# Bias row, degree root and clear moved into the expert loop of layer 0, and the gate of layer 1 taken in six parts inside its loop

### Which function is being tuned?

```python
xn = _layernorm(x)
x = x + L0_gnn(xn, src, dst, edge_weight, ...) + L0_mix(xn, ...)
x = x + L0_ffn(_layernorm(x), ...)      # one routing for all nodes, 2 of 8 experts
xn = _layernorm(x)
x = x + L1_gnn(xn, edge_index, ...) + L1_mix(xn, ...)
x = x + L1_ffn(_layernorm(x), ...)      # 2 of 16 experts for each node

def L0_ffn(x):
    logits = mean(x, axis=nodes) @ Wr + br
    ...                                 # softmax, capacity, softmax, top 2
    h = gelu(x @ W1[e] + b1[e]);  y = h @ W2[e] + b2[e]
    return _layer_norm(sum_e w[e] * y + x, gamma, beta)

def L1_gnn(x):
    deg = segment_sum(ones, dst); dinv = rsqrt(deg)
    agg = segment_sum(dinv[src] * dinv[dst] * x[src], dst)
    return gelu(agg @ W1 + b1) @ W2 + b2

def L1_ffn(x):
    gate_logits = x @ gate_w + gate_b
    topk_vals, topk_idx = top_k(gate_logits, 2)
    ...
```

### Which lines change?

The clear of ACC moves behind GpSimd's beta adds. The degree root on ScalarE comes after the GELUs of chunk 0. The f0 loop of TensorE is written out, and the matmul of the bias row stands ahead of the second expert's up matmuls of chunk 0. VectorE frees the down banks ahead of the diagonal, and waits for the bias add chunk by chunk. In layer 1 the norm, turn and gate go by six parts, the last of one tile, and the gate's bias and the two largest are taken by part inside the loop. In both loops VectorE waits, ahead of the window add, for its own earlier reads of ACC.

```diff
+PARTS1 = ((0, 5), (5, 10), (10, 15), (15, 20), (20, 24), (24, 25))
+NPART1 = len(PARTS1)
-ROWS = [max(UP[i * U + U - 1] + 2, MIX[U - 1] + 1) for i in range(NI)]
-TURN = [ROWS[o // U] + 2 + o % U // 2 for o in range(T)]
-STEPS = TURN[T - 1] + 2
+ROWS = [max(UP[hi - 1] + 2, MIX[U - 1] + 1) for lo, hi in PARTS1]
+TURN = [ROWS[PART1[o]] + 2 + (o - PARTS1[PART1[o]][0]) // 2 for o in range(T)]
+CHOOSE = [TURN[hi - 1] + 2 for lo, hi in PARTS1]
+STEPS = CHOOSE[-1]
@@ GpSimd
             stage_end(pool, 1)
-            nc.gpsimd.memset(ACC[:, 0:KD, :], 0.0)
             pool.wait_ge(S("f0_brow"), 2)
...
                 nc.gpsimd.tensor_tensor(xx, xx, gb0[:, 1:2, :].to_broadcast((P, U, D)), ALU.add)\
                     .then_inc(S("x_beta"), 1)
+            nc.gpsimd.memset(ACC[:, 0:KD, :], 0.0)
             stage_end(pool, 2)
@@ ScalarE
-            root_of(fn, dinvc[:, :])
             nc.scalar.sem_inc(S("f0_upfree"), 4)
...
             for c in range(NCH):
                 f0_up(c)
+                if c == 0:
+                    root_of(fn, dinvc[:, :])
@@ TensorE
-            pe.wait_ge(S("f0_brow"), 1)
-            nc.tensor.matmul(PS[:, 2, 0:D], ones[0:1, :], f0row_[0:1, 2 * D:3 * D], start=True, stop=True)\
-                .then_inc(S("route_mm"), 1)
-            with pe.Fori(0, NCH) as c:
+            for c in range(NCH):
                 for e in range(TOPK):
+                    if (c, e) == (0, 1):
+                        pe.wait_ge(S("f0_brow"), 1)
+                        nc.tensor.matmul(PS[:, 2, 0:D], ones[0:1, :], f0row_[0:1, 2 * D:3 * D], start=True, stop=True)\
+                            .then_inc(S("route_mm"), 1)
@@ VectorE, loop of layer 0
                 if g < GR:
+                    fed = sum(N0[o] - 1 < g for o in range(T))
+                    if fed > 0:
+                        v.wait_ge(S("n0_u"), fed)
                     add_window(v, 0, g)
@@ VectorE, f0
             nc.vector.tensor_copy(f0row_[:, 0:D], PS[:, 2, 0:D]).then_inc(S("f0_brow"), 1)
+            v.wait_ge(S("f0_brow"), 2)
+            nc.vector.sem_inc(S("f0_dfree"), U)
...
-            nc.vector.sem_inc(S("f0_dfree"), U)
             v.wait_ge(S("w_f0n"), 32)
-            v.wait_ge(S("x_beta"), NI)
             for c in range(NCH):
+                v.wait_ge(S("x_beta"), c + 1)
@@ VectorE, loop of layer 1
+            def choose(i):
+                lo, hi = PARTS1[i]
+                if lo == 0:
+                    v.wait_ge(S("w_gate"), 32)
+                v.wait_ge(S("f1_gated"), hi)
+                ch(nc.vector.tensor_tensor(lg[:, T - hi:T - lo, :], v3(PS[:, 1, (T - hi) * E1:(T - lo) * E1], E1),
+                                           by_expert(grow_, hi - lo), ALU.add))
+                for t in range(T - hi, T - lo):
+                    ins = nc.vector.max(out=top[:, t, :], in_=lg[:, t, :])
+                ch(ins)
+                for t in range(T - hi, T - lo):
+                    ins = nc.vector.max_index(out=topi[:, t, :], in_max=top[:, t, :], in_values=lg[:, t, :])
+                ch(ins)
...
+                    if CHOOSE[i] == g:
+                        choose(i)
                 if g < GR:
+                    scaled = sum(UP[o] - 1 < g for o in range(T))
+                    if scaled > 0:
+                        v.wait_ge(S("g1_agg"), scaled)
                     add_window(v, 1, g)
...
-            v.wait_ge(S("f1_gated"), T)
+            choose(NPART1 - 1)
-            ch(nc.vector.tensor_tensor(lg, v3(PS[:, 1, 0:T * E1], E1), by_expert(grow_), ALU.add))
-            for t in range(T):
-                ins = nc.vector.max(out=top[:, t, :], in_=lg[:, t, :])
-            ch(ins)
-            for t in range(T):
-                ins = nc.vector.max_index(out=topi[:, t, :], in_max=top[:, t, :], in_values=lg[:, t, :])
-            ch(ins)
```

More of the change, by code:

```diff
@@ L75 @@
 EVENTS = len(EVENT)
-ROWS = [max(UP[i * U + U - 1] + 2, MIX[U - 1] + 1) for i in range(NI)]
-TURN = [ROWS[o // U] + 2 + o % U // 2 for o in range(T)]
-STEPS = TURN[T - 1] + 2
+PARTS1 = ((0, 5), (5, 10), (10, 15), (15, 20), (20, 24), (24, 25))
+NPART1 = len(PARTS1)
+PART1 = [next(p for p, (lo, hi) in enumerate(PARTS1) if lo <= o < hi) for o in range(T)]
+ROWS = [max(UP[hi - 1] + 2, MIX[U - 1] + 1) for lo, hi in PARTS1]
+TURN = [ROWS[PART1[o]] + 2 + (o - PARTS1[PART1[o]][0]) // 2 for o in range(T)]
+CHOOSE = [TURN[hi - 1] + 2 for lo, hi in PARTS1]
+STEPS = CHOOSE[-1]
 BIG = 16384.0
@@ L536, in pair_end, with rows_by_act, rows_by_dve @@
         def pair_end(o):
-            return min(o // U * U + o % U // 2 * 2 + 2, o // U * U + U)
+            lo, hi = PARTS1[PART1[o]]
+            return min(lo + (o - lo) // 2 * 2 + 2, hi)
+        def rows_by_act(n):
+            return sum(min(hi - lo, LNS) for lo, hi in PARTS1 if hi <= n)
+        def rows_by_dve(n):
+            return sum(max(hi - lo - LNS, 0) for lo, hi in PARTS1 if hi <= n)
         def mixed_rows(bank):
@@ L560, in turned @@
         def turned(o):
-            return v3(PS[:, 0, o % U % 2 * D:(o % U % 2 + 1) * D], P)
+            lo, hi = PARTS1[PART1[o]]
+            return v3(PS[:, 0, (o - lo) % 2 * D:((o - lo) % 2 + 1) * D], P)
         def up_pe(pe, s, c, weights, rhs, at0, units):
@@ L700, in store_rows @@
             def store_rows(i):
-                sp.wait_ge(S("f1_mb"), (i + 1) * (U - LNS))
-                sp.wait_ge(S("f1_mb_act"), (i + 1) * LNS)
+                sp.wait_ge(S("f1_mb"), rows_by_dve((i + 1) * U))
+                sp.wait_ge(S("f1_mb_act"), rows_by_act((i + 1) * U))
                 at = slice((NI - 1 - i) * U, (NI - i) * U)
@@ L788, in _ @@
             read_rows(pool, 1, xs_dram)
-            pool.wait_ge(S("ln_scale"), 2 * NI + NPART + NCH)
+            pool.wait_ge(S("ln_scale"), NI + NPART + NCH + NPART1)
             nc.gpsimd.iota(mine, pattern=[[1, TOPK], [TOPK * P, T]], base=1, channel_multiplier=TOPK,
@@ L795, in _ @@
                 xx = X[:, (NI - 1 - i) * U:(NI - i) * U, :]
-                pool.wait_ge(S("f1_mb"), (i + 1) * (U - LNS))
-                pool.wait_ge(S("f1_mb_act"), (i + 1) * LNS)
+                pool.wait_ge(S("f1_mb"), rows_by_dve((i + 1) * U))
+                pool.wait_ge(S("f1_mb_act"), rows_by_act((i + 1) * U))
                 nc.gpsimd.tensor_tensor(xx, xx, betab.rearrange("p (a d) -> p a d", a=1).to_broadcast((P, U, D)),
@@ L1062, in _ @@
                         gelu(o)
-                for i in range(NI):
+                for i, (lo, hi) in enumerate(PARTS1):
                     if ROWS[i] == g:
-                        at = slice((NI - 1 - i) * U, (NI - i) * U)
+                        at = slice(T - hi, T - lo)
                         act.wait_ge(S("ln_var"), NI + NPART + NCH + i + 1)
@@ L1069, in _ @@
                         act.wait_ge(S("ln_scale"), NI + NPART + NCH + i + 1)
-                        for o in range(i * U, i * U + LNS):
+                        for o in range(lo, min(lo + LNS, hi)):
                             t = tile_at(o)
@@ L1102, in _ @@
                 at = slice(i * U, (i + 1) * U)
-                act.wait_ge(S("ln_var"), 2 * NI + NPART + NCH + i + 1)
+                act.wait_ge(S("ln_var"), NI + NPART + NCH + NPART1 + i + 1)
                 nc.scalar.activation(rs[:, at], rs[:, at], ACT.Sqrt).then_inc(S("ln_root"), 1)
-                act.wait_ge(S("ln_scale"), 2 * NI + NPART + NCH + i + 1)
+                act.wait_ge(S("ln_scale"), NI + NPART + NCH + NPART1 + i + 1)
                 for t in range(i * U, (i + 1) * U):
@@ L1382, in turn_row @@
             def turn_row(o):
-                if o % U < LNS:
-                    pe.wait_ge(S("f1_mb_act"), o // U * LNS + o % U + 1)
-                else:
-                    pe.wait_ge(S("f1_mb"), o // U * (U - LNS) + o % U - LNS + 1)
-                if o % U % 2 == 0 and o > 0:
+                lo, hi = PARTS1[PART1[o]]
+                if o - lo < LNS:
+                    pe.wait_ge(S("f1_mb_act"), rows_by_act(lo) + o - lo + 1)
+                else:
+                    pe.wait_ge(S("f1_mb"), rows_by_dve(lo) + o - lo - LNS + 1)
+                if (o - lo) % 2 == 0 and o > 0:
                     pe.wait_ge(S("f1_row"), o)
@@ L1937, in row_variance @@
             def row_variance(i):
-                at = slice((NI - 1 - i) * U, (NI - i) * U)
-                v.wait_ge(S("f1_stats"), (i + 1) * U)
-                for t in range((NI - 1 - i) * U, (NI - i) * U):
+                lo, hi = PARTS1[i]
+                at = slice(T - hi, T - lo)
+                v.wait_ge(S("f1_stats"), hi)
+                for t in range(T - hi, T - lo):
                     ins = nc.vector.bn_aggr(mv[:, t, :], st[:, t, :])
@@ L1951, in scaled_rows @@
                 v.wait_ge(S("ln_scale"), NI + NPART + NCH + i + 1)
-                for o in range(i * U + LNS, (i + 1) * U):
+                for o in range(lo + LNS, hi):
                     t = tile_at(o)
@@ L1961, in add_bias, with by_expert @@
```

(24 more changed lines are left out.)

### Where does the old version spend its time?

One profiled execution on the slowest core, in us unless ns is written; L12 is line 12 of the kernel. 1 busy time (PEld: TensorE's weight loads), 2 busy tenths in 40 slices (PEclk: granted clock), 3 DMA queues, 4 the chain that ended last, 5 costly groups with the idle time before them and its releaser, 6 DMA issues.

```text
span 1763.1 us, 28240 instructions
## 1 busy us (share of the span) xinstructions
PE 1463.8 (83%) x9758; PEld 1341.7 (76%) x9758; DVE 956.1 (54%) x2633; ACT 634.0 (36%) x1814; POOL 989.9 (56%) x970
## 2 busy tenths in 40 slices
PE   1999999989898619999588999999898459999950
PEld 0889988988898507777388899988887349999950
DVE  8227779787879661233677763333232473333337
ACT  2435465656555412444422112212111103333322
POOL 3657777777666243000477777777776334555523
PEclk9989999999999759999777779889998669999985
DMA  6323333333332110000333333434343651222243
GB/s 207 107 78 102 103 100 99 102 95 101 87 94 81 39 61 0 15 15 30 118 105 103 105 103 110 121 105 120 106 120 96 249 170 63 71 67 69 70 149 105
DMA packets 87202, 169.30 MB, mean 96 GB/s; under 512 B 20303, under 2 KB 49274, under 8 KB 87069
## 3 DMA queue, kind: packets, MB, share of 16 engines
q0 software_dynamic: 43776, 119.60, 23.4%
q1 hardware_dynamic: 42945, 47.39, 8.2%
q10 hardware_dynamic: 348, 0.60, 0.1%
HBM read 145.82 MB, written 21.70 MB: 95 GB/s over the span
## 4 chain that ended last, share of the span: by engine, by line
PE 63%; DVE 21%; issue 5%; ACT 5%; POOL 3%; DMA 2%; DVEq 1%; SPq 0%; POOLq 0%; ACTq 0%
PE PS L427 15%; PE PS L1455 7%; PE PS L1467 6%; PE PS L1353 6%; PE PS L570 5%; PE PS L1310 5%; PE PS L1371 5%; DVE work L1639 3%; POOL work L414 3%; PE PS L1189 1%; PE PS L1149 1%; PE PS L1221 1%; DVE big L440 1%; DVE work L1740 1%; DVEq L438 1%
## 5 line engine op out<-in xcount | busy, mean ns | idle before, releaser
L414 POOL DMA_INDIRECT work<-xs_table,tables x392 | 383.1, 977 | 300.7 <-issue 297.0
L414 POOL DMA_INDIRECT work<-xn_table,tables x392 | 392.5, 1001 | 181.5 <-issue 136.8
L427 PE MATMUL PS<-work 128*128 128x80 f32 x3136 | 430.7, 297 | 41.8 <-issue 24.4
L427 PEld LDWEIGHTS PS<-work 128*128 128x128 f32 x3136 | 417.6, 213 | 51.0 <-issue 31.5
L440 DVE TENSOR_TENSOR big<-big,PS 128x240 f32 (+1 forms) x196 | 71.0, 362 | 288.9 <-PE PS L427 177.2
L877 ACT ACTIVATE work<-work,tables 128x80 f32<-128x80 bf16 x392 | 109.1, 352 | 123.0 <-DVE work L1740 122.2
L1044 ACT ACTIVATE work<-PS,work 128x128 f32<-128x128 f32 x200 | 56.1, 372 | 225.0 <-PE PS L1353 224.9
L1089 ACT ACTIVATE work<-PS,f0r 128x128 f32<-128x128 f32 x256 | 73.0, 368 | 156.5 <-PE PS L1455 156.5
L1455 PEld LDWEIGHTS PS<-tables,work 128*128 128x128 f32 x1024 | 122.1, 196 | 2.7 <-issue 1.1
L1455 PE MATMUL PS<-tables,work 128*128 128x128 f32 x1024 | 122.4, 279 | 0.7 <-DVE work L2143 0.7
L1467 PE MATMUL PS<-work 128*128 x512 | 119.4, 379 | 0.0
(11 more groups left out here) (413 smaller groups left out, 2440.1 us busy)
## 6 DMA issues: line engine op xcount, KB each, us to landing
big<-in_f_w SPq DMA_DIRECT2D x1, 8192.0 KB, 25.5
work<-in_f_w SPq DMA_DIRECT2D x1, 8192.0 KB, 35.1
work<-expert_rows SPq DMA_DIRECT2D x5, 1280.0 KB, 11.0
work<-xn_table,tables POOLq DMA_INDIRECT x392
work<-xs_table,tables POOLq DMA_INDIRECT x392
xn_table<-MB SPq DMA_DIRECT2D x5, 640.0 KB, 3.3
xs_table<-MB SPq DMA_DIRECT2D x5, 640.0 KB, 3.3
token_rows<-MB SPq DMA_DIRECT2D x5, 640.0 KB, 3.9
```

Of the source, the lines that this page charges most:

```text
L414: nc.gpsimd.indirect_dma_start(out=gath[:, g % B, j, :], out_offset=None, in_=dram, in_offset=bass.IndirectOffsetOnAxis(ap=idx[:, GR - 1 - ...
L427: ins = nc.tensor.matmul(PS[:, 5 + g % 2, k * W:(k + 1) * W], gath[:, g % B, j, k * P:(k + 1) * P], oh[:, g % RINGS[layer], j, :], start=j ...
```

### What were the times without the change?

| what | value |
|---|---|
| median of 3 runs | 1763.68 us (1763.45 to 1767.8) |
| the profiled execution | 1764.86 us, span 1763.1 us |
| mean granted clock of TensorE | 0.887 of full |
| busy: PE, DVE, ACT, POOL | 83%, 54%, 36%, 56% of the span |
| chain of waits, by engine | PE 63%, DVE 21%, issue 5%, ACT 5%, POOL 3%, DMA 2% |
| 642 to 657 us: PE, DVE, POOL busy | 1.37, 14.39, 11.63 us; granted clock 0.50 |
| 657 to 677 us: PE, DVE, POOL busy | 19.68, 2.44, 19.50 us; granted clock 0.88 |
| 1348 to 1366 us: PE, DVE, POOL busy | 12.04, 2.58, 9.45 us; granted clock 0.59 |
| DMA from 1420 to 1430 us, and from 1430 to 1440 us | 333 GB/s, 4 GB/s |

### What was predicted before the run?

Two serial stretches were taken to matter: routing to first up matmul, and the end of the second loop. 18.9 + 12.8 - 1.5 - 1.5 = 28.7 us less, giving 1735 us, range 1727 to 1746.

### What happened to the run time?

The kernel now needs 1.0% less time.

| kernel | median | ratio to the kernel before, 95% interval |
|---|---|---|
| before | 1763.68 us (1760.16 to 1767.8, 5 runs) | |
| after | 1747.95 us (1743.64 to 1751.17, 5 runs) | 0.9896 (0.9875 to 0.9916) |

The medians differ by 15.7 us; the interval of the ratio stands for 14.8 to 22.0 us.

A forecast was written before the change was run, and what follows sets the result against it.

The forecast's parts named there:

- The clear on GpSimd slows an operation of the routing: First layer, routing: the eight-element reduction takes 4.97 us beside the clear, 0.23 the second time; moving the clear saves about 4.7 us.
- The up matmuls start when the weights have landed: Start of the f0 loop: first up matmul no longer waits for the degree root, 14.8 us less; bias row gives back 0.6.
- One tile in the last part and choosing inside the loop: End of the second loop: turning and gating shrink to 2.6 us, gate row and choosing to 0.5; about 12.8 us less.
- The expert weights do not become the limit: After the second loop: weights stop loading at about 1430, routing asks near 1435, so this load just stays off the limit.
- The turns in the last gather steps: Second loop: four other tiles are turned while TensorE waits for rows anyway; cost put at 1.5 us.
- the added waits: Both loops: waits before each window add, together with the choosing inside the loop, cost VectorE time, 1.5 us.
- The opposite case of the prediction: Both loops: each wait empties VectorE's queue, delaying window adds; 0.3 us in some 140 steps, 42 us, kernel 1777 us; slower 0.02.

### Why the gain was 15.7 us and not 28.7

The direction was right, and so was the account of the first layer. The time, 1747.95 us, lies 2 us above the top of the range (1727 to 1746). **The measured gain is that of the first-layer part: up matmuls that start when their weights land (15 us) and an operation of the routing that GpSimd's clear no longer holds up (4.6 us). The second-layer part brings nothing measurable, because the 12.9 us that it saves behind the loop move small VectorE operations into the time of GpSimd's beta adds, which hold them up for 11.6 us.** With the first-layer part alone (clear, degree root and bias row moved, down banks freed earlier, bias adds waited for chunk by chunk) the kernel took 1746.36 us (ratio 0.989, interval 0.985 to 0.9929); with the second-layer part and the added waits alone 1766.24 us (ratio 0.9989, interval 0.9966 to 1.0013).

- *The clear on GpSimd slows an operation of the routing; moving it saves 4.7 us.* Right. Beside the clear the operation ended at 626.09 us, 0.03 us behind the clear. With the clear alone moved it took 0.23 us instead of 4.97, and the way from the routing to the first up matmul 32.3 us instead of 36.9. The prediction called it a reduction; it is the subtraction of the maximum from eight values (a TENSOR_SCALAR). The reduction just ahead of it took 0.16 us beside the same clear. So it matters which operation meets GpSimd, and the prediction did not ask that.
- *The up matmuls start when the weights have landed: 14.8 us less, 0.6 back for the bias row, and nothing else comes back.* Right. The way from routing to up fell by a further 15.0 to 15.3 us, to 17.0 us in the changed kernel and 17.3 us with the first-layer part alone, the bias row's matmul took 0.62 us, and the f0 stretch stayed at 220 us. Diagonal and root fit behind chunk 0's matmuls; GpSimd's adds ran on into chunk 1, to 685.5 us, at no cost that shows. That it was the place of the root, and not another of the moves made with it, rests on the profile, where the up matmuls waited for ScalarE's signal behind the root; no run moves the root alone.
- *One tile in the last part and choosing inside the loop: 12.8 us less behind the loop.* The size of the saved work was right: turns, gates and choosing went from 15.9 to 3.0 us, 12.9 less. The step failed in taking this as a gain of time: it left the operations behind the choosing at their old price without asking what GpSimd does at their new time. Right behind stand five operations on 25 columns, 1.3 us together in the kernel before. There the beta adds (five in a row, 14.3 us, begun when the beta row lands just after the last rows) ended at 1397.57, when VectorE had just reached the first of the five. Now VectorE reaches the five at the adds' start, and they take 2.3 to 2.8 us each, 12.9 together. 12.9 - 11.6, and 0.3 for the norm of one tile instead of five, make the 1.6 us that the stretch from the last add to X to the first comparison became shorter (20.2 to 18.6). With the adds left out of the changed kernel the stretch was 7.0 us; left out of the kernel before, 19.9 instead of 20.2. The prediction had the same mechanism in hand in its first paragraph and did not look for it in its second. So of the sum's 12.8 us this term measured 1.6 in the changed kernel, and 1.1 with the second-layer part alone.
- *The expert weights do not become the limit.* Right: in the kernel without the adds, which asks for them earliest, at 1423.5 us, the DMA rate had already fallen to 79 GB/s between 1420 and 1425 us, from 348 between 1405 and 1415, and the chain does not pass through the load.
- *The turns in the last gather steps cost 1.5 us, the added waits 1.5 us.* Neither is seen, and neither could be: both are smaller than the scatter. The loop of layer 1 took 499.2 to 501.2 us in the three kernels with both the parts and the waits, 499.0 to 501.8 in the four without the parts, and without the two waits the changed kernel took 1747.99 us. The opposite case of the prediction, 42 us lost to the waits, did not occur.

The two profiled executions differ by 21.2 us, the medians by 15.7. The profiles have 19.9 us from the routing to the first up matmul, 1.6 behind the loop, 2.8 ahead of the first window add, 2.6 in the second loop and 1.6 in the rest, against 7.3 more in the loop of layer 0. Over the eight profiled kernels that loop took 559.4 to 568.0 us, and its shortest was the kernel before. At one of the places where the two profiles part, the same matmuls run at another granted clock: 1.00 (2.4 GHz) from 349.1 to 350.7 us before, 0.59 on average, so mostly 1.2 GHz, from 350.4 to 352.5 us after. TensorE's timeline of the kernel before, and then after, in the same step (start, busy, operation):

```profile
349.15 1.50 PE L1201 MATMUL PS<-work 128*128 128x128 f32 x12
```

```profile
350.34 2.36 PE L1213 MATMUL PS<-work 128*128 128x128 f32 x12
```

The four kernels with the second-layer part had 564.1 to 568.0 us in that loop, the four without it 559.4 to 564.6, though the instructions of the kernel without the waits and of the one with the first-layer part alone are the same in it. Whether that is more than chance stays open; one profile of each kernel does not decide it.

The Trainium skill, "SBUF — State Buffer", section "Who interferes with whom", says that VectorE and GpSimd share one pair of ports, held for a whole instruction, and that it is taken by copy, cast and tensor_scalar in their two-port modes, and by operations with two SBUF inputs against a GpSimd instruction that reads SBUF. This case agrees: beside the adds a cast took 2.80 us instead of 0.18, and a product of two SBUF inputs 2.46 instead of 0.18; beside the clear a tensor_scalar took 4.97 instead of 0.23, and a reduction 0.16.

### What carries over to other kernels?

When work ahead of a serial chain is shortened, look at what runs on the neighbouring engine at the new time of each operation in the chain: 12.9 us saved here became 1.6, as five operations of 0.2 to 0.5 us moved under 14 us of GpSimd adds. The operations of 8 and 25 columns that took microseconds here were waiting, not working: a blocked operation shows as busy, and what gives it away is the GpSimd instruction that ends when it does. The trace of the kernel before had a warning of this on its chain: ahead of the degree root, two operations on 25 columns took 2.06 and 2.81 us beside GpSimd's adds. A signal that frees a buffer only behind unrelated work (here the first up banks behind the degree root) cost its full wait, 15 us, since the weights had landed by then. Whether the last beta adds could stand later, where they hold up nothing, no run tried; the 11.6 us are what such a place could give back at most.

### What did the runs show of the hardware that was not expected?

Which operations are held up beside GpSimd's adds is sharply divided. Beside them a subtraction, addition, product or cast on 25 columns took 2.3 to 2.8 us, a reciprocal on the same columns 0.33 us (0.33 without the adds too), and in the kernel before 25 largest-value operations took 2.0 us in all (2.0 without the adds too).

A short operation can lose to more than one GpSimd instruction in a row. In the changed kernel, in f0, the addition of the constant to five variances (0.17 us elsewhere) took 8.14 us. VectorE's timeline, and then GpSimd's:

```profile
682.99 8.14 DVE L618 TENSOR_SCALAR rs<-mv 128x5 f32<-128x5 f32 x1
```

```profile
671.24 14.28 POOL L793 TENSOR_TENSOR X<-X,work 128x1280 f32 x5
685.46 5.65 POOL L795 MEMSET big<- 128x6656 f32 x1
```

It started during the last of these adds, did not get its turn when that ended at 685.5, and finished with the clear, at 691.1. The root that needs it starts on ScalarE only at 699.1 us, behind the last GELU of the chunk, so the delay costs nothing there; on a chain it would have cost 8 us.
